# A gated cross-attention block and two attention layers on eight cores: the first stage laid out anew

## The chip, the cores and the metric

The program runs on the eight cores of one Trainium2 chip, each with its own TensorE (PE), VectorE (DVE), ScalarE (ACT), GpSimd (POOL) and SyncE (SP, which here only issues DMAs). No core talks to another. The metric is the device time of the slowest core in microseconds (us). Two runs of the kernel before took 153.78 and 167.75 us, median 160.77; the execution that was profiled took 154.96 us.

## The reference

Per batch element b (4 of them, 256 rows of x and 256 rows of context, width 256, fp32):

```
a   = layer_norm(ctx) * gamma + beta                      # gated attention, 16 heads of 16
out = softmax((x Wq^T)(a Wk^T)^T / 4, masked) (a Wv^T)
x   = x + tanh(gate) * (out Wo^T)
for i in 1, 2:                                            # 16 heads of 128, context NOT normalised
    h  = layer_norm(x)
    kh = ctx wk_i + bk_i, one bias key appended per head; vh = ctx wv_i + bv_i, one bias value appended
    x  = x + softmax((h wq_i + bq_i) kh^T / sqrt(128)) vh wo_i + bo_i
x   = x + gelu(layer_norm(x) w_fc1 + b_fc1) w_fc2 + b_fc2
```

The keys and values of both layers depend on the context and the weights alone, so they can be projected at any time, also while the gated attention runs.

## The kernel before, in words

A core owns 128 rows of x of one batch element and all 256 rows of its context. Fp32 operands of the large products are split in two fp32r parts, "high" (a copy rounded by ACT) and "low" (the rest, a subtraction), and a product is three passes (`three_passes`, L267 to L269). The weights come from HBM by quads of four heads (512 KB each for wq, wk, wv, wo), eight quads for the two layers, in two buffers per kind. ACT makes the high parts (`splits_hi`, L717), POOL the low parts (`splits_lo`, L1081).

The work of the layers goes by pairs of heads, 16 in all. A *key projection* (K, p) is 12 passes of 256 columns for a pair; a *value projection* (V, n, tt) is 6 passes of 512 columns for a quad and half of the context. Both write a bank of `ring`, three PSUM banks that are handed out in a fixed cycle (`projection_order`, `take_bank`): PE waits for the consumer of the item three places earlier. `key_hi` (ACT, L741) and `key_lo` (DVE, L894) empty a key bank, `value_add` (DVE, L887) a value bank.

The gated attention is eight steps k of two heads: `gated_scores` (PE L517), `gated_maxima` (DVE L953), `exponentials` (ACT L726), `normalise` (DVE L875 and L878), `transposes` (PE L502) and `copy_transposed` (ACT L734), then values and output. PE runs them in a pipeline with two steps between scores and transposes. The table `GATED_FILL` says which projections PE does after which step, `END_FILL` which ones at the seams between stages, `STEP_FILL` which ones in the steps of the layers. `ACT_HI` and `POOL_LO` say at which step the halves of a quad's weights are split (step -11 + k in gated step k).

Ahead of step 0 stands the first stage, written out by hand on each engine. PE: ten `keep_warm` products of zeros while the context loads, transposes of the context (L455), of x (L459), of the normalised context (L464), then the gated query product "Q0" (L471), gated keys of half 0 (`gated_keys(0)`, L482), gated value rows (L491), scores of step 0. Each engine executes its own list in order, and so does SP's queue of DMAs. The order of later loads on SP comes from a sorted list of steps; a load waits until both splits of the buffer's former tenant are done, the two halves of `wo` each for their own.

Layer norms: DVE statistics (L855, L858), a square root on ACT (L707, with a table load before and after it, L702), a reciprocal on DVE (L861), then the scaling on DVE (L864). In layer steps DVE also splits `wo` (L918), ahead of `normalise` in its order.

Of the kernel before, what the change touches and what calls it, by code (L numbers as in the profile page):

```python
# [1203 lines left out]
```

## Time and profile before

| | |
|---|---|
| profiled execution | 154.96 us |
| its span, slowest core (core 4) | 153.2 us; the other cores 146.8 to 151.0 |
| time outside the span | 1.76 us |
| PE busy | 143.6 us (94%) |
| DVE, ACT, POOL busy | 67%, 66%, 48% |
| DMA | 23.58 MB, mean 154 GB/s |
| PE clock granted by slice | full, but for 2 of 40 slices (15.3 to 23.0 us) at 0.5 and 0.6 |

A busy share is an average over stages with different limits. The time of the kernel is that of its slowest core, so a cost on one core only counts as far as that core stays the slowest. Times in the rows below are microseconds from the start of that core's span.

### The profile page before, as it was taken

The numbers are of one execution on the slowest core, as the hardware profiler recorded it, in microseconds if no ns is written. First come the engines' busy times: TensorE is split into PE (matmuls) and PEld (weight loads), VectorE is DVE, ScalarE is ACT, GpSimd is POOL, SyncE is SP. The second block draws the span as 40 slices with busy tenths as digits, with TensorE's granted clock in tenths as the row PEclk, the third lists the DMA queues.
The fourth block names the chain that finished last, engine by engine and source line by source line (L and its number), as shares of the span: only waits on it lengthen the run. The fifth ranks groups of instructions, "written<-read, shape, count | busy, mean of one in ns | idle before, by whom it ended". The sixth has DMA issues, their size and how long they took to land.

```text
span 153.2 us, 3307 instructions; the slowest of 8 cores (146.8 to 153.2 us)
## 1 busy us (share of the span) xinstructions
PE 143.6 (94%) x1094; PEld 130.2 (85%) x1094; DVE 103.3 (67%) x325; ACT 101.7 (66%) x276; POOL 74.0 (48%) x81
## 2 busy tenths in 40 slices
PE   7993999999999999999679999999999999999993
PEld 7772778868878999999669989999999999979992
DVE  0753728778656588966098893756998998853471
ACT  3543826998877579879646767565979667636550
POOL 3076564489352049838295990001977966300000
PEclk9999569999999999999999999999999999999999
DMA  5999995299839459995963975004758322000001
GB/s 129 209 282 286 123 237 184 31 146 326 269 86 323 163 157 183 103 348 85 314 241 119 266 306 156 4 0 166 292 85 240 119 64 67 10 0 0 4 0 34
DMA packets 8689, 23.58 MB, mean 154 GB/s; under 512 B 1104, under 2 KB 1488, under 8 KB 8416
## 3 DMA queue, kind: packets, MB, share of 16 engines
q1 hardware_dynamic: 8672, 23.36, 56.1%
q8 instruction: 9, 0.15, 0.4%
q14 instruction: 8, 0.07, 0.2%
HBM read 23.21 MB, written 0.15 MB: 153 GB/s over the span
## 4 chain that ended last, share of the span: by engine, by line
PE 57%; DMA 11%; ACT 10%; DVE 8%; issue 7%; POOL 5%; SPq 2%; ACTq 0%; DVEq 0%
PE ring L267 7%; DMA wo_raw<-wo 7%; PE ring L268 7%; PE ring L269 7%; PE ring L431 6%; PE a_ps L593 6%; ACT pr L726 5%; PE pt_ps L502 5%; DVE pr L878 3%; DMA bv_s<-bv_rows 3%; PE ring L675 2%; PE o_ps L267 2%; PE o_ps L268 2%; PE o_ps L269 2%; PE sc L445 2%
## 5 line engine op out<-in xcount | busy, mean ns | idle before, releaser
L1089 POOL TENSOR_TENSOR woL<-wo_raw,woH 128x512 fp32r<-128x512 f32 x15 | 19.2, 1283 | 30.0 <-DVE woH L918 30.0
L1081 POOL TENSOR_TENSOR wvL<-wv_raw,wvH 128x512 fp32r<-128x512 f32 x15 | 19.5, 1310 | 11.6 <-ACT wvH L717 11.6
L1081 POOL TENSOR_TENSOR wkL<-wk_raw,wkH 128x512 fp32r<-128x512 f32 x16 | 20.6, 1309 | 7.4 <-ACT wkH L717 7.2
L878 DVE TENSOR_SCALAR_CACHE_REDUCE pr<-pr,rs 128x256 f32<-128x256 f32 x48 | 21.1, 477 | 0.8
L734 ACT ACTIVATE pt<-pt_ps 128x512 f32<-128x512 f32 x24 | 14.3, 594 | 8.0 <-PE pt_ps L502 7.8
L267 PE MATMUL ring<-ctxH,wkH 128*128 128x256 f32 x64 | 19.1, 298 | 0.0
L502 PE MATMUL pt_ps<-ident,pr 128*128 128x128 f32 x96 | 15.5, 285 | 3.0 <-DVE pr L878 2.6
L268 PE MATMUL ring<-ctxL,wkH 128*128 128x256 f32 x64 | 17.9, 279 | 0.0
L269 PE MATMUL ring<-ctxH,wkL 128*128 128x256 f32 x64 | 17.9, 279 | 0.0
L726 ACT ACTIVATE pr<-sc,nb 128x257 f32<-128x257 f32 x32 | 14.9, 475 | 4.4 <-DVE nb L871 4.1
L431 PE MATMUL ring<-hT,wq_raw 128*128 128x128 f32 x128 | 17.0, 275 | 0.0
L502 PEld LDWEIGHTS pt_ps<-ident,pr 128*128 128x128 f32 x96 | 11.1, 145 | 6.0 <-DVE pr L878 5.0
L894 DVE SCALAR_TENSOR_TENSOR kL<-ring,kH 128x512 fp32r<-128x512 f32 x16 | 11.0, 688 | 7.6 <-ACT kH L741 7.5
L593 PE MATMUL a_ps<-pt,v 128*128 128x128 f32 x120 | 16.0, 276 | 0.0
L431 PEld LDWEIGHTS ring<-hT,wq_raw 128*128 128x128 f32 x128 | 15.7, 191 | 0.2
L761 ACT ACTIVATE aH<-a_ps,prm 128x128 fp32r<-128x128 f32 x30 | 9.4, 365 | 8.6 <-PE a_ps L593 8.5
L593 PEld LDWEIGHTS a_ps<-pt,v 128*128 128x128 f32 x120 | 14.7, 191 | 0.3 <-issue 0.2
L267 PE MATMUL ring<-wvH,ctxH 128*128 128x512 f32 x32 | 14.9, 465 | 0.0
L268 PE MATMUL ring<-wvL,ctxH 128*128 128x512 f32 x32 | 13.4, 420 | 0.0
L269 PE MATMUL ring<-wvH,ctxL 128*128 128x512 f32 x32 | 13.3, 417 | 0.0
L911 DVE SCALAR_TENSOR_TENSOR aL<-a_ps,prm,aH 128x128 fp32r<-128x128 f32 x30 | 9.1, 344 | 4.7 <-ACT aH L761 4.7
L887 DVE TENSOR_TENSOR v<-ring,beta 128x512 f32<-128x512 f32 x16 | 10.9, 685 | 2.0 <-PE ring L269 2.0
(129 smaller groups left out, 377.0 us busy)
## 6 DMA issues: line engine op xcount, KB each, us to landing
wv_raw<-wv SPq DMA_DIRECT2D x8, 512.0 KB, 7.7
wk_raw<-wk SPq DMA_DIRECT2D x8, 512.0 KB, 7.0
wq_raw<-wq SPq DMA_DIRECT2D x8, 512.0 KB, 7.4
wo_raw<-wo SPq DMA_DIRECT2D x16, 256.0 KB, 5.2
beta<-beta_rows SPq DMA_DIRECT2D x8, 256.0 KB, 7.6
w_s<-w SPq DMA_DIRECT2D x2, 1024.0 KB, 7.7
w0o_s<-w0o SPq DMA_DIRECT2D x1, 512.0 KB, 6.5
rows_b<-out_rows SPq DMA_DIRECT2D x1, 384.0 KB, 10.0
```

The source lines that it names most:

```text
L267: pe.matmul(dst, lhs[0], rhs[0], start=first, stop=False)
L268: pe.matmul(dst, lhs[0], rhs[1], start=False, stop=False)
L269: return pe.matmul(dst, lhs[1], rhs[0], start=False, stop=last)
L431: mm = pe.matmul(dst[:, h * P:(h + 1) * P], wq_raw[:, n % 2, c:c + HD], hT[:, kt, :], start=kt == 0, stop=kt == KT - 1)
L502: mm = pe.transpose(pt_ps[:, c:c + P], pr[:, s % 2, h, tt * P:(tt + 1) * P], ident[:, :])
L593: mm = pe.matmul(heads_bank(p, h), v[:, n % VSLOTS, tt, hh * HD:(hh + 1) * HD], pt[:, (G0 + p) % PT_SLOTS, (h * TT + tt) * P:(h * TT + tt ...
L726: e = act.activation(pr[:, s % 2, h, 0:width], src[:, h, 0:width], ACT.Exp, bias=nb[:, s % 2, h:h + 1], scale=scale, accum_out=sm[:, s % 2 ...
L734: act.activation(pt[:, s % PT_SLOTS, :], pt_ps[:, :], ACT.Copy).then_inc(pt_cp, 1)
L878: t = dve.tensor_scalar(pr[:, s % 2, h, 0:SEQ], pr[:, s % 2, h, 0:SEQ], rs[:, s % 2, h:h + 1], None, ALU.mult, ALU.add, accum_out=told[:, ...
L894: dve.scalar_tensor_tensor(kL[:, n % VSLOTS, hh:hh + 2, 0:SEQ], ring_bank((K, p))[:, :].rearrange("p (h t) -> p h t", h=2), SCALE, as_f32( ...
L1081: pool.tensor_tensor(half(flat(lo[:, n % WSLOTS]), h), half(raw[:, n % 2, :], h), as_f32(half(flat(hi[:, n % WSLOTS]), h)), ALU.subtract). ...
L1089: pool.tensor_tensor(half(flat(woL[:, n % 2]), h), half(wo_raw[:, :], h), as_f32(half(flat(woH[:, n % 2]), h)), ALU.subtract).then_inc(wo_ ...
```

## The change

- `WARM_UP` falls from 10 to 5; two `keep_warm` products each are put after the transposes of the context and after those of x. At the end of the program 4 become 2.
- The ring cycle gets (K, 0) between LN0 and K0. PE projects key pair 0 between Q0 and `gated_keys(0)`, pair 1 after the scores of step 0, pair 2 after those of step 1. `GATED_FILL` now holds K1 to K5 beside five value projections (before: K0 to K3 beside five); two key projections fewer stand in the first layer (`STEP_FILL` 2 and 4 are empty). A fifth slot for keys (`KSLOTS`) makes room.
- Key weights are split by pairs of heads, not by row halves of the quad, so a pair can be projected when its half is ready. The first two key quads are loaded as two pairs each. The order of SP's first loads changes, with key pair 0 second; the parameters, the two bias rows and the mask are issued by ACT. The bias rows are laid on 128 partitions of 32 elements (before 8 of 512).
- Layer norm: DVE adds eps, POOL raises to the power -0.5; ACT's square root stays for the last norm only. That one is scaled, transposed and shifted by halves.
- DVE makes the low part of the context ahead of the normalised context. The copy of x^T moves from DVE to ACT. One half of V0's low weights moves from DVE to POOL.

```diff
-WARM_UP = 10
+WARM_UP = 5
+KSLOTS = 5
-GATED_FILL = {1: [(V, 0, 0)], 2: [(V, 0, 1)], 3: [(K, 0)], 4: [(K, 1)], 5: [(V, 1, 0)], 6: [(V, 1, 1)], 7: [(K, 2)],
-              8: [(K, 3)], 9: [(V, 2, 0)]}
+GATED_FILL = {0: [(K, 1)], 1: [(K, 2)], 2: [(K, 3)], 3: [(V, 0, 0)], 4: [(V, 0, 1)], 5: [(V, 1, 0)], 6: [(V, 1, 1)],
+              7: [(K, 4)], 8: [(K, 5)], 9: [(V, 2, 0)]}
 STEP_FILL = {
-    0: [(K, 6)], 1: [(K, 7)], 2: [(K, 8)], 3: [], 4: [(K, 9)], 5: [(V, 4, 0)], 6: [(V, 4, 1)], 7: [(V, 5, 0)],
+    0: [(K, 8)], 1: [(K, 9)], 2: [], 3: [], 4: [], 5: [(V, 4, 0)], 6: [(V, 4, 1)], 7: [(V, 5, 0)],
...
-ACT_HI = {-12: [(V, 0, 0), (V, 0, 1)], -10: [(K, 0, 0), (K, 0, 1)], -9: [(V, 1, 0)], -8: [(V, 1, 1)],
-          -7: [(K, 1, 0), (K, 1, 1)], -6: [(V, 2, 0), (V, 2, 1)], -5: [(K, 2, 0), (K, 2, 1)],
+SPLITS = {-12: [(K, 0, 0), (K, 0, 1)], -11: [(K, 1, 0)], -10: [(K, 1, 1)], -9: [(V, 0, 0), (V, 0, 1)],
+          -8: [(V, 1, 0)], -7: [(V, 1, 1)], -6: [(K, 2, 0), (K, 2, 1)], -5: [(V, 2, 0)], -4: [(V, 2, 1)],
+          -3: [(V, 3, 0), (V, 3, 1)], -2: [(K, 3, 0), (K, 3, 1)], -1: [(K, 4, 0), (K, 4, 1)],
...
-    order = ["Q0", "LN0", "K0"]
+    order = ["Q0", "LN0", (K, 0), "K0"]
...
             sp.dma_start(flat(c_rows[:, :, :]), ctx_rows).then_inc(d_crows, 16)
+            load_wk_pair(0, 0)
+            sp.dma_start(x[:, :], x_rows).then_inc(d_x, 16)
             sp.dma_start(flat(w0q_s[:, :, :]), w0q).then_inc(d_w0q, 16)
-            sp.dma_start(x[:, :], x_rows).then_inc(d_x, 16)
-            sp.dma_start(prm[:, :], cols).then_inc(d_prm, 16)
             sp.dma_start(flat(w0k_s[:, :, :]), w0k).then_inc(d_w0k, 16)
-            sp.dma_start(mask8[:, :], mask_rows).then_inc(d_mask, 16)
-            sp.dma_start(flat(bv_s[:, :, :]), bv_rows).then_inc(d_bv, 16)
+            load_wk_pair(0, 1)
             sp.dma_start(flat(w0v_s[:, :, :]), w0v).then_inc(d_w0v, 16)
+            sp.wait_ge(beta_done, 1)
...
+            keep_warm(2)
             pe.wait_ge(d_x, 16)
...
+            pe.wait_ge(c_lo, 1)
+            project_k(0)
             gated_keys(0)
             gated_rows()
...
-            load_table(ACT.Sqrt, 0)
-            norm_deviation(0)
             load_table(ACT.Exp, 1)
+            act.dma_start(prm[:, :], cols).then_inc(d_prm, 16)
+            for i in range(2):
+                act.dma_start(bv_s[:, i, :], bass.AP(tensor=bv_rows.tensor, offset=bv_rows.offset + i * QW, ap=[
+                    [2 * QW, QUADS], [BW, QW // BW], [1, BW]])).then_inc(d_bv, 16)
+            act.dma_start(mask8[:, :], mask_rows).then_inc(d_mask, 16)
...
+            def norm_power(i, tiles):
+                pool.wait_ge(ln_ve_in, i + 1)
+                pool.tensor_tensor(ln_rstd[:, 0:tiles], ln_ve[:, 0:tiles], neg_half[:, 0:tiles],
+                                   ALU.pow).then_inc(ln_rs, 1)
```

How the lists move, at the places on which the prediction rests. First PE from the gated keys of half 0 to the first fill. In these rows `a_ps<-w0v_s,anT` are the gated value rows, `sc<-` the gated scores, `ring<-ctxH,wkH` and the two after it passes of a key projection, `ring<-wvH,ctxH` of a value projection. Before:

```order
L482 MATMUL ring<-anT,w0k_s 128x256 x2
L491 MATMUL a_ps<-w0v_s,anT 128x256 x4
L517 MATMUL sc<-k0H,q0mH 128x256 x2
L517 MATMUL sc<-k0L,q0mH 128x256 x2
L517 MATMUL sc<-k0H,q0mL 128x256 x2
L482 MATMUL ring<-anT,w0k_s 128x256 x2
L517 MATMUL sc<-k0H,q0mH 128x256 x2
L517 MATMUL sc<-k0L,q0mH 128x256 x2
L517 MATMUL sc<-k0H,q0mL 128x256 x2
L267 MATMUL ring<-wvH,ctxH 128x512
```

Now:

```order
L264 MATMUL ring<-ctxH,wkH 128x256
L265 MATMUL ring<-ctxL,wkH 128x256
L266 MATMUL ring<-ctxH,wkL 128x256
L494 MATMUL ring<-anT,w0k_s 128x256 x2
L503 MATMUL a_ps<-w0v_s,anT 128x256 x4
L529 MATMUL sc<-k0H,q0mH 128x256 x2
L529 MATMUL sc<-k0L,q0mH 128x256 x2
L529 MATMUL sc<-k0H,q0mL 128x256 x2
L264 MATMUL ring<-ctxH,wkH 128x256
L265 MATMUL ring<-ctxL,wkH 128x256
L266 MATMUL ring<-ctxH,wkL 128x256
```

The first three rows are the last of key pair 0, the last three the first of pair 1; the second half of the gated keys, which stood right after the scores of step 0, now comes after pair 1.

Second DVE at the head, where `c_n` is the normalised context and `ctxL` the low part of the context. Before:

```order
L855 BN_STATS ln_st<-c_rows 128x6 x2
L858 BN_AGGR ln_mv<-ln_st 128x2 x2
L861 RECIPROCAL ln_rstd<-ln_sd 128x2
L864 TENSOR_SCALAR c_n<-c_rows,ln_mv,ln_rstd 128x256 x2
L963 COPY xt<-sc 128x256
L966 TENSOR_SCALAR anT<-pt_ps,prm 128x256
L969 TENSOR_TENSOR ctxL<-o_ps,ctxH 128x512
```

Now:

```order
L880 BN_STATS ln_st<-c_rows 128x6 x2
L883 BN_AGGR ln_mv<-ln_st 128x2 x2
L888 TENSOR_SCALAR ln_ve<-ln_mv 128x2
L994 TENSOR_TENSOR ctxL<-o_ps,ctxH 128x512
L893 TENSOR_SCALAR c_n<-c_rows,ln_mv,ln_rstd 128x256 x2
L999 TENSOR_SCALAR anT<-pt_ps,prm 128x256
```

The low part of the context is put ahead of the normalised one, which waits for it.

Third ACT from the exponentials of step 0 to those of step 2; `pt<-pt_ps` is the copy of step 0's transposes. Before:

```order
L726 ACTIVATE pr,sm<-s,nb 128x256 x2
L698 ACTIVATE k0H<-ring 128x256
L717 ACTIVATE wkH<-wk_raw 128x512 x2
L726 ACTIVATE pr,sm<-s,nb 128x256 x2
L734 ACTIVATE pt<-pt_ps 128x512
L717 ACTIVATE wvH<-wv_raw 128x512
L726 ACTIVATE pr,sm<-s,nb 128x256 x2
```

Now:

```order
L746 ACTIVATE pr,sm<-s,nb 128x256 x2
L714 ACTIVATE k0H<-ring 128x256
L761 ACTIVATE kH<-ring 128x2x256
L736 ACTIVATE wkH<-wk_raw 128x2x256
L746 ACTIVATE pr,sm<-s,nb 128x256 x2
L754 ACTIVATE pt<-pt_ps 128x512
L761 ACTIVATE kH<-ring 128x2x256
L736 ACTIVATE wvH<-wv_raw 128x512 x2
L746 ACTIVATE pr,sm<-s,nb 128x256 x2
```

Both halves of value quad 0 are now rounded here, behind two more key copies; before they were rounded ahead of step 0.

## Rows read from the trace of the kernel before

**Rows 1.** The cores: span and mean granted clock of one of them.

```profile
core 0: 150.4 us, clock 1.000
```

**Rows 2.** Timeline of PE, core 4: start, us, engine, line, operation, count, [idle before <-releaser].

```profile
1.04 4.19 PE L445 MATMUL sc<-zero 128*128 128x128 f32 x20 [1.04 <-DVE eps L960]
5.07 0.60 PE L455 MATMUL o_ps<-ident,c_rows 128*128 128x128 f32 x4
6.98 1.16 PE L471 MATMUL ring<-xt,w0q_s 128*128 128x128 f32 x8
8.32 1.10 PE L482 MATMUL ring<-anT,w0k_s 128*128 128x256 f32 x4 [0.18 <-ACT anT L693]
...
11.53 0.28 PE L517 MATMUL sc<-k0H,q0mL 32*128 32x256 f32 x2
...
15.29 0.58 PE L517 MATMUL sc<-k0H,q0mH 32*128 32x256 f32 x2 [2.42 <-DVE nb L953]
```

**Rows 3.** Windows of five us, core 4: busy time of PE, PEld, DVE, ACT, POOL, PEclk, DMA.

```profile
15.00:20.00 5.00, 4.71 (x17) 3.80 (x18) 3.97 (x18) 3.38 (x11) 3.21 (x3) 0.50 0.95 160
```

**Rows 4.** Timeline of DVE, core 0: first maxima, x of both seams.

```profile
14.62 0.42 DVE L953 CUSTOM_DVE_ANT_0 s<-sc,maskb 128x256 f32<-128x256 f32 x1
43.51 0.47 DVE L997 SCALAR_TENSOR_TENSOR x<-o_ps,prm,x 128x256 f32<-128x256 f32 x1
92.87 0.42 DVE L1002 TENSOR_TENSOR x<-o_ps,xb 128x256 f32<-128x256 f32 x1
```

**Rows 5.** Timeline of DVE, core 4: the same three places.

```profile
14.47 0.41 DVE L953 CUSTOM_DVE_ANT_0 s<-sc,maskb 128x256 f32<-128x256 f32 x1
45.74 0.47 DVE L997 SCALAR_TENSOR_TENSOR x<-o_ps,prm,x 128x256 f32<-128x256 f32 x1
96.56 0.42 DVE L1002 TENSOR_TENSOR x<-o_ps,xb 128x256 f32<-128x256 f32 x1
```

**Rows 6.** Timeline of DVE, core 2: x of both seams.

```profile
42.29 0.48 DVE L997 SCALAR_TENSOR_TENSOR x<-o_ps,prm,x 128x256 f32<-128x256 f32 x1
90.30 0.42 DVE L1002 TENSOR_TENSOR x<-o_ps,xb 128x256 f32<-128x256 f32 x1
```

**Rows 7.** The chain that ended last, core 4: one piece in the first layer.

```profile
65.10 11.12 DMA wo_raw<-wo
```

**Rows 8.** Timeline of DVE, core 4, first fifteen us.

```profile
4.26 0.75 DVE L855 BATCH_NORM_STATS2 ln_st<-c_rows 128x6 f32<-128x256 f32 x2 [3.27 <-DMA c_rows<-ctx_rows]
...
5.86 0.73 DVE L864 TENSOR_SCALAR c_n<-c_rows,ln_mv,ln_rstd 128x256 f32<-128x256 f32 x2
...
7.75 0.69 DVE L969 TENSOR_TENSOR ctxL<-o_ps,ctxH 128x512 fp32r<-128x512 f32 x1
9.05 0.87 DVE L933 SCALAR_TENSOR_TENSOR q0mL<-ring,prm,q0mH 128x256 fp32r<-128x256 f32 x2 [0.61 <-ACT q0mH L780]
...
13.86 0.69 DVE L975 TENSOR_TENSOR wvL<-wv_raw,wvH 128x512 fp32r<-128x512 f32 x1 [3.56 <-ACT wvH L717]
```

**Rows 9.** Timeline of ACT and POOL, core 4, 7 to 10 us.

```profile
7.14 0.58 ACT L776 ACTIVATE ctxH<-o_ps 128x512 fp32r<-128x512 f32 x1
...
8.68 1.26 POOL L1097 TENSOR_TENSOR beta_s<-bv_s 8x512 f32<-8x512 f32 x1 [6.26 <-DMA bv_s<-bv_rows]
```

**Rows 10.** Timeline of PE, core 4: first pass of a key projection, first product after it.

```profile
48.31 0.36 PE L267 MATMUL ring<-ctxH,wkH 128*128 128x256 f32 x1
...
49.80 1.05 PE L431 MATMUL ring<-hT,wq_raw 128*128 128x128 f32 x8
```

**Rows 11.** Timeline of ACT and POOL, core 4: one gated step that splits both halves.

```profile
30.71 0.59 ACT L734 ACTIVATE pt<-pt_ps 128x512 f32<-128x512 f32 x1
...
31.66 1.16 ACT L717 ACTIVATE wvH<-wv_raw 128x512 fp32r<-128x512 f32 x2
...
32.38 2.54 POOL L1081 TENSOR_TENSOR wvL<-wv_raw,wvH 128x512 fp32r<-128x512 f32 x2 [0.45 <-ACT wvH L717]
```

**Rows 12.** Timeline of PE, core 4, tail: the last warm-up products.

```profile
142.99 1.06 PE L445 MATMUL sc<-zero 128*128 128x128 f32 x8
```

More of the change, by code:

```diff
@@ L48 @@
 QUADS = LAYERS * HEADS // QUAD
+BW = QUADS * QW // P
 LQ = HEADS // QUAD
@@ L223, in build_program @@
         d_bv, d_rows_out = sem("d_bv"), sem("d_rows_out")
+        d_wk_pair = [[sem(f"d_wk{n}_pair{h}") for h in range(2)] for n in range(2)]
         d_wo = [sem(f"d_wo{h}") for h in range(2)]
@@ L664, in _ @@
             keep_warm(9)
-            norm_transposes(NORMS - 1)
-            keep_warm(4)
+            for kt in range(KT):
+                pe.wait_ge(ln_xn, TT + NORMS - 1 + kt)
+                pe.transpose((pt_ps, a_ps)[kt][:, 0:P], xn[:, kt * P:(kt + 1) * P], ident[:, :]).then_inc(ln_tr, 1)
+            keep_warm(2)
             pe.wait_ge(d_w1, 16)
@@ L960, in _ @@
             dve.memset(eps[:, :], EPS).then_inc(consts, 1)
-            norm(0, [c_rows[:, t, :] for t in range(TT)], [c_n[:, t, :] for t in range(TT)], 0)
-            dve.wait_ge(x_tr, 1)
-            dve.tensor_copy(flat(xt[:, :, :]), sc[:, 1, 0:KT * P]).then_inc(x_cp, 1)
+            dve.wait_ge(d_crows, 16)
+            norm_stats([c_rows[:, t, :] for t in range(TT)], 0)
+            norm_variance(0, TT, TT)
+            dve.wait_ge(c_hi, 1)
+            dve.tensor_tensor(flat(ctxL[:, :, :]), o_ps[:, :], as_f32(flat(ctxH[:, :, :])),
+                              ALU.subtract).then_inc(c_lo, 1)
+            norm_scale(0, [c_rows[:, t, :] for t in range(TT)], [c_n[:, t, :] for t in range(TT)])
             dve.wait_ge(d_prm, 16)
@@ L967, in _ @@
                               prm[:, C_LN + KT + 1:C_LN + KT + 2], ALU.mult, ALU.add).then_inc(ln_aff, 1)
-            dve.wait_ge(c_hi, 1)
-            dve.tensor_tensor(flat(ctxL[:, :, :]), o_ps[:, :], as_f32(flat(ctxH[:, :, :])),
-                              ALU.subtract).then_inc(c_lo, 1)
             mask_queries()
+            key_lo(0)
             gated_keys_lo(0)
-            dve.wait_ge(wv_hi[0], 1)
-            dve.tensor_tensor(half(flat(wvL[:, 0]), 0), half(wv_raw[:, 0, :], 0), as_f32(half(flat(wvH[:, 0]), 0)),
-                              ALU.subtract).then_inc(wv_lo[0], 1)
             dve.wait_ge(mask_ready, 1)
@@ L1076, in splits_lo @@
             def splits_lo(step):
-                for kind, n, h in POOL_LO.get(step, []):
+                for kind, n, h in SPLITS.get(step, []):
                     raw, hi, lo, ready, done = {
@@ L1116, in _ @@
                     pool.wait_ge(kb_lo, 1)
-                    for n in range(VSLOTS):
+                    for n in range(KSLOTS):
                         key_bias(n)
+            norm_power(1, 1)
             pool.wait_ge(d_rows, 16)
```

160 lines of the change are left out of this document (95 added, 65 removed).

## The prediction, made before the changed kernel was run

> **What bounds the kernel now.** I read the cores first: the slowest one is the time, and even a core that runs at full clock throughout takes 150.4 us [rows 1]. Then PE's first stage on core 4, product by product [rows 2], and the clock granted there [rows 3]; then three marks on DVE, the first maxima of the gated attention and the two updates of x that end it and the first layer [rows 4 to 6]; then the chain of waits [rows 7]; last DVE, ACT and POOL beside PE's first stage [rows 8, 9], and the durations of what the change moves [rows 10 to 12].
>
> Three things are to be seen. First, PE waits 2.42 us at the second gated step for the first maxima [rows 2]: its scores had ended at 11.53 + 0.28 = 11.81, but DVE has the low part of a value weight ahead of the maxima in its order, and waited 3.56 us for ACT's high part [rows 8], so they started at 14.47 [rows 5]. After that wait the clock of core 4 is at 0.50, the lower of the two levels (1.2 of 2.4 GHz) [rows 3]; core 0 kept 1.000 [rows 1]. From first maxima to the first x core 0 takes 43.51 - 14.62 = 28.89 us [rows 4], core 4 45.74 - 14.47 = 31.27 [rows 5]: the lower clock costs 2.4. Second, beyond this point PE has something to do nearly all the time, so work taken off it counts in full, and work given to it costs in full. Third, the first layer takes 48.01 us on core 2 [rows 6], 49.36 on core 0 and 50.82 on core 4. The chain on core 4 runs through a load of wo with 11.12 us in it [rows 7]; I read the 1.35 and 2.81 us above core 2 as waiting for late loads of wo.
>
> **The first stage.** The context lands at about 4.3 [rows 8], but its transposes start at 5.07, since ten warm-ups of two passes (4.19/20 = 0.21 each) run to 5.23 [rows 2]; five end near 3.1. So transposes 4.3 to 4.9, ctxH 0.58 [rows 9] and ctxL 0.69 [rows 8] to about 6.3. The normalised context c_n now stands behind ctxL on DVE: 6.3 + 0.73 = 7.05 instead of 6.59 [rows 8], 0.46 later. Q0 started 0.39 behind the end of c_n, so 7.44 instead of 6.98, and q0mL ends as before 2.94 behind Q0's start (9.05 + 0.87 - 6.98) [rows 2, 8]: 10.38. The four warm-ups put in between cost nothing, as PE waits for c_n there. Key pair 0, 12 passes in 49.80 - 48.31 = 1.49 us [rows 10], stands at 8.60 to 10.09, inside the wait for q0mL, if its low weights are there: POOL needs 2.54/2 = 1.27 per half [rows 11] and the bias rows first; with those an estimated 2 us earlier than 8.68 [rows 9], which the new layout and queue are to give, it ends near 8.3. From gated keys to the end of the scores it was 11.81 - 8.32 = 3.49 [rows 2]: 10.43 to 13.92, the maxima at 13.96, with no value weight ahead of them any more. **-0.5 on core 4, -0.66 on core 0** [rows 4, 5]. That is little, as the wait that ended at 14.47 is exchanged for work.
>
> The power on POOL has no row. Below it cannot gain more than the square root and reciprocal it replaces; above, POOL's row nearest in kind, a tensor_tensor of 8x512, took 1.26 [rows 9]. At the first norm it has cover, as c_n waits for ctxL till 6.3 and the statistics end by 5.9. At the two seams it stands against what it replaces, with projections for PE beside it. I take 0 (a 128x2 operand is far smaller than 512 columns), with up to +2.4 over all at 1.26. The issues of DMAs by ACT fall in its idle time: 0; without cover they would move ctxH, and with it c_n, one for one.
>
> **From the first maxima to x.** One more projection stands here (five key pairs where there were four): +1.49 [rows 10]. The gated keys of half 1, which PE did before the maxima, now come after: +1.10 [rows 2]. K3 takes the bank that DVE's low part of the gated keys frees, which stands in DVE's order behind the normalisation and a key copy: between 0 and 0.58 + 0.69 = 1.27 [rows 8, 9], the middle, +0.65. The first value projection, V(0,0), waits for low weights that are split in the same step: POOL ends its two halves 32.38 + 2.54 - 30.71 = 4.21 behind the copy of the transposes [rows 11], PE comes round in about 28.89/9 = 3.2 [rows 4]: +1.0. The transposes of step 0 wait behind another key copy on ACT (0 to 0.58): +0.5. Against these stand waits that the new fills cover, between 0 and the 2.42 seen [rows 2]; on an undisturbed core part of that wait was already spent ahead of the maxima, so I take half, -1.15. Sum 1.49 + 1.10 + 0.65 + 1.0 + 0.5 - 1.15 = **+3.6 on core 0**. On core 4 the 2.4 of the lower clock is given back, as PE has key pair 1 to do where it waited: **+1.2**.
>
> **The first layer.** Two key projections fewer where PE has no gap: **-3.0** (2 x 1.49). wo: two keys' loads are out of its way earlier, but steps without fill reach wo about 3 us sooner. Between nothing and the whole excess I take half: **-1.4 on core 4** (of 2.81), **-0.7 on core 0** (of 1.35). **Tail**: four of eight warm-up passes go, 1.06/2 = 0.53 [rows 12]; between 0 and that, with the halved norm, **-0.4**.
>
> **Sum.** The profiled execution took 154.96, its span 153.2, so 1.76 lie outside. Core 4: 154.96 - 0.5 + 1.2 - 3.0 - 1.4 - 0.4 = 150.9. Core 0: 150.4 - 0.66 + 3.6 - 3.0 - 0.7 - 0.4 = 149.2, with 1.76 151.0. The cores draw level, and **151.0** is the forecast. Note what it consists of: on core 0 first stage and shift together come to nothing, and the gain on the slowest core is the clock, the loads of wo and the tail. The profiled execution stands 3.6% below the median of the two runs, 160.77, which lie 14 us apart; I forecast for executions like the profiled one and the lower run (153.78), mean 154.4. A measurement here tells about 2% from no change: 151.3 and 157.5.
>
> **Rivals.** (a) *No new waits.* The wait of V(0,0) and that for the bank (1.65) don't come about and the whole of the wo excess goes (1.4 more on core 4, 0.65 on core 0). Core 0 then gives 151.0 - 1.65 - 0.65 = 148.7, core 4 150.9 - 1.65 - 1.4 = 147.9; the slower, 148.7. For it: DVE and ACT are busy two thirds of the span. Against: the row of POOL's split. Chance 0.16.
>
> (b) *The bias rows land no earlier from the second queue.* They are added at 8.68 as before [rows 9], POOL's first key half ends at 8.68 + 0.3 + 1.27 = 10.25, key pair 0 runs 10.25 to 11.75 and the gated keys come 1.3 later: 152.3. For it: POOL waited 6.26 us for that load with the queues already shared. Against: it stood late in SP's list. Chance 0.10. The Trainium skill ("Trainium Kernel Development and Optimization", Key Constraints) says of DMAs issued from SP, ACT and POOL that they share the same 16 engines, and that "issuing from several engines concurrently only saves the sequencer's issue time"; by that this part of the change would give 152.3. No run here shows it yet.
>
> (c) *Loads of wo set the pace of the first layer*, as the 11.12 us piece suggests [rows 7]: the two key projections taken out only lengthen waits, 3.0 more: 154.0. For it: wo's wait is in the chain of the slowest core. Against: core 2 took 48.01 with the same loads. Chance 0.18.
>
> (d) *The clock, on the other side.* With five warm-ups PE is idle from about 3.1 to 4.3, and again around the norm; the clock may be at the lower level through the first stage, as it was on core 4 after an idle time of 2.42 [rows 2, 3]. PE work on the path up to the first maxima is about 0.60 (transposes of the context) + 0.6 (of c_n, as many) + 1.16 + 3.49 = 5.9 us [rows 2]; at half clock it doubles, and some 0.9 of the 5.9 falls into PE's waits for c_n and q0mL: +5.0, on 151.0 **156.0**, slower than 154.4 from about 4 us of such work on, and if it lasts to the third gated step, 159 to 160. For: rows 3. Against: the first products of the program ran at 0.21, as at full clock, with nothing ahead of them, and the idle times are shorter than 2.42. Chance 0.12, three quarters of it beyond 157.5. The Trainium skill ("TensorE: Matmul & The Clock Gate", Part 1: The HAM clock gate) holds that "the default state is throttled, and activity releases the throttle", which speaks for fewer warm-ups being dearer and would give 156.0. The 0.50 after the wait agrees; the first products at 0.21 do not.
>
> **How the numbers follow.** The forecast has 0.44; its terms' bounds spread it from 149 to 153, some 0.28 below 151.3. With (a) 0.16: faster by over 2% 0.44. Slower by over 2%: 0.09, from (d). The rest, 0.47, is the forecast's upper part, (b), (c) and the mild part of (d). The range goes from 148.0, the core of (a), to 154.9, which takes in (b) and (c); (d) and the edge of (a) are left out. Cases of both signs hold no more than 0.12 against it.
>
> **What would show it.** First maxima near 14.0 on all cores; key pair 0 done before q0mL; V(0,0) waiting for POOL's wvL, by about 1 us; x of the first seam near 46.5; 45 to 47 us from there to the second x, and less waiting for DMA at the wo splits; granted clock full in the first 25 us; the power on POOL well below 1.26. It is wrong if x comes at 44 or 49, if the first layer stays at 48 or above, or if the lower clock appears.

## The result, and the profile after

The changed kernel takes 158.99 us (median of 11 runs), the kernel before 154.31 in the same comparison; the ratio is **1.031, 95% interval 1.027 to 1.035**. It is slower; 151.0 was forecast, with a range to 154.9. In some executions of either kernel one die, or one core, falls behind: ratios, and the medians of the table below, are over the executions without that, the two medians here over all. The profiled execution took 158.52 us, with a span of 156.7.

The slowest core of the changed kernel, as [rows 1]; then three pieces of the chain that ended last, core 5 (start, us, what):

```profile
core 5: 156.7 us, clock 1.000
```

```profile
1.87 7.33 DMA x<-x_rows
...
49.83 5.00 POOL wkL L1116 x4
...
72.78 7.06 DMA wo_raw<-wo
```

The slowest core is no longer one with a low mean clock. The chain has two pieces that the chain before did not: x itself, 7.33 us from issue to landing, and four low splits of key weights on POOL. A load of wo is still in it, 7.06 us of it where it was 11.12 on core 4 before [rows 7].

PE's first stage on core 5, to be read against [rows 2]:

```profile
1.05 2.50 PE L454 MATMUL sc<-zero 128*128 128x128 f32 x10 [1.05 <-DVE eps L989]
3.84 1.09 PE L464 MATMUL o_ps<-ident,c_rows 128*128 128x128 f32 x4 [0.29 <-DMA c_rows<-ctx_rows]
...
9.24 0.69 PE L469 MATMUL sc<-ident,x 128*128 128x128 f32 x2 [3.45 <-DMA x<-x_rows]
9.72 1.06 PE L454 MATMUL sc<-zero 128*128 128x128 f32 x4
10.58 0.42 PE L475 MATMUL ring<-ident,c_n 128*128 128x128 f32 x1
10.79 0.42 PE L475 MATMUL pt_ps<-ident,c_n 128*128 128x128 f32 x1
...
11.43 1.91 PE L482 MATMUL ring<-xt,w0q_s 128*128 128x128 f32 x8
...
15.19 1.13 PE L494 MATMUL ring<-anT,w0k_s 128*128 128x256 f32 x4 [0.24 <-DVE q0mL L962]
```

The context starts early, as intended. But PE then waits 3.45 us for x, whose transposes stand ahead of those of c_n, ready since about 6.9. The two `keep_warm` products that the change put behind the transposes of x come next and hold those of c_n from 9.72 to 10.58, another 0.86 us. Q0 starts at 11.43 instead of 7.44. The passes there start 0.21 us apart (10.58, 10.79) and Q0 takes 1.91 us; before, Q0 took 1.16 [rows 2].

The marks on DVE, core 5, against [rows 4, 5]:

```profile
18.75 0.42 DVE L982 CUSTOM_DVE_ANT_0 s<-sc,maskb 128x256 f32<-128x256 f32 x1 [1.56 <-PE sc L529]
...
51.61 0.48 DVE L1024 SCALAR_TENSOR_TENSOR x<-o_ps,prm,x 128x256 f32<-128x256 f32 x1
...
100.11 0.42 DVE L1029 TENSOR_TENSOR x<-o_ps,xb 128x256 f32<-128x256 f32 x1
```

First maxima at 17.4 to 19.0 on the eight cores, 13.4 to 14.7 before.

The first seam, core 2 (timeline of POOL, DVE and PE):

```profile
48.44 5.01 POOL L1116 TENSOR_TENSOR wkL<-wk_raw,wkH 128x512 fp32r<-128x512 f32 x4
53.43 0.54 POOL L1130 TENSOR_TENSOR ln_rstd<-ln_ve,neg_half 128x1 f32<-128x1 f32 x1
54.01 0.41 DVE L893 TENSOR_SCALAR xn<-x,ln_mv,ln_rstd 128x256 f32<-128x256 f32 x1 [2.40 <-POOL ln_rstd L1130]
54.47 0.44 PE L407 MATMUL pt_ps<-ident,xn 128*128 128x128 f32 x2 [1.63 <-DVE xn L893]
```

The power takes 0.54 us, but stands on POOL behind 5.01 us of key splits; DVE waits 2.40 us for it and PE 1.63. Before, PE had no wait there.

### The profile page after: what moved, and what is told of

Its sections match the earlier page's. It is cut to its first block, busy times and chain, and to the rows that moved or that the text cites. A ratio compares the mean times of both kernels' runs of the same rounds, so it can differ in the third digit from the quotient of the medians.

```text
span 156.7 us, 3288 instructions; the slowest of 8 cores (153.7 to 156.7 us)
## 1 busy us (share of the span) xinstructions
PE 143.2 (91%) x1088; PEld 129.3 (83%) x1088; DVE 102.2 (65%) x324; ACT 94.5 (60%) x264; POOL 74.5 (48%) x85
## 4 chain that ended last, share of the span: by engine, by line
PE 58%; POOL 10%; DMA 9%; ACT 8%; DVE 8%; issue 5%; SPq 1%; ACTq 0%; DVEq 0%
PE ring L440 6%; PE ring L264 6%; PE a_ps L607 6%; PE ring L266 6%; PE ring L265 6%; POOL wvL L1116 5%; DMA x<-x_rows 5%; PE pt_ps L514 5%; DMA wo_raw<-wo 5%; ACT pr L746 3%; POOL wkL L1116 3%; DVE pr L907 3%; PE ring L691 2%; PE o_ps L264 2%; PE sc L454 2%
## 5 line engine op out<-in xcount | busy, mean ns | idle before, releaser
L1116 POOL TENSOR_TENSOR wvL<-wv_raw,wvH 128x512 fp32r<-128x512 f32 x16 | 20.7, 1308 | 14.2 <-ACT wvH L736 14.2
L1116 POOL TENSOR_TENSOR wkL<-wk_raw,wkH 128x512 fp32r<-128x512 f32 x14 | 18.2, 1319 | 7.6 <-ACT wkH L736 7.6
L266 PE MATMUL ring<-ctxH,wkL 128*128 128x256 f32 x64 | 17.9, 280 | 0.0
L746 ACT ACTIVATE pr<-sc,nb 128x257 f32<-128x257 f32 x32 | 14.9, 476 | 3.7 <-DVE nb L900 3.3
L264 PE MATMUL ring<-wvH,ctxH 128*128 128x512 f32 x32 | 13.8, 431 | 1.7 <-POOL wvL L1116 1.7
L607 PEld LDWEIGHTS a_ps<-pt,v 128*128 128x128 f32 x120 | 14.7, 191 | 0.3 <-issue 0.2
L761 ACT ACTIVATE kH<-ring 128x512 fp32r<-128x512 f32 x16 | 9.6, 597 | 8.6 <-PE ring L266 8.6
L514 PEld LDWEIGHTS pt_ps<-ident,pr 128*128 128x128 f32 x96 | 10.6, 141 | 4.9 <-DVE pr L907 3.8
L746 ACT ACTIVATE pr<-s,nb 128x256 f32<-128x256 f32 x16 | 8.0, 502 | 8.6 <-DVE nb L982 8.6
L264 PEld LDWEIGHTS ring<-ctxH,wkH 128*128 128x128 f32 x64 | 12.2, 191 | 0.8 <-DVE k0L L967 0.5
L265 PE MATMUL ring<-wvL,ctxH 128*128 128x512 f32 x32 | 12.6, 395 | 0.0
## 6 DMA issues: line engine op xcount, KB each, us to landing
w0o_s<-w0o SPq DMA_DIRECT2D x1, 512.0 KB, 10.5
```

Of the source, the lines that this page charges most:

```text
L264: pe.matmul(dst, lhs[0], rhs[0], start=first, stop=False)
L265: pe.matmul(dst, lhs[0], rhs[1], start=False, stop=False)
L266: return pe.matmul(dst, lhs[1], rhs[0], start=False, stop=last)
L514: mm = pe.transpose(pt_ps[:, c:c + P], pr[:, s % 2, h, tt * P:(tt + 1) * P], ident[:, :])
L607: mm = pe.matmul(heads_bank(p, h), v[:, n % VSLOTS, tt, hh * HD:(hh + 1) * HD], pt[:, (G0 + p) % PT_SLOTS, (h * TT + tt) * P:(h * TT + tt ...
L746: e = act.activation(pr[:, s % 2, h, 0:width], src[:, h, 0:width], ACT.Exp, bias=nb[:, s % 2, h:h + 1], scale=scale, accum_out=sm[:, s % 2 ...
```

## The experiments

Ratios are against the kernel before on the same chip; the kernels of one group shared a chip, so their medians compare within the group. The table gives, from the traces, the spread over the eight cores of first maxima (T), T to the first x, first x to second (L0), and the medians in us; the change itself stands first.

| kernel | T | T to x | L0 | us | ratio [interval] |
|---|---|---|---|---|---|
| before | 13.4-14.7 | 28.9-31.3 | 48.0-50.8 | 154.12 | 1 |
| changed | 17.4-19.0 | 32.9 | 47.1-48.8 | 158.88 | 1.031 [1.027, 1.035] |
| e1_order | 16.0-17.9 | 32.9-34.0 | 47.1-50.6 | 158.89 | 1.036 [1.027, 1.046] |
| e2_sp_small | 16.6-21.0 | 32.9-34.3 | 47.1-49.1 | 158.72 | 1.036 [1.024, 1.048] |
| e3_layout8 | 16.7-18.4 | 32.9 | 47.0-49.6 | 159.71 | 1.042 [1.027, 1.057] |
| e4_warm10 | 14.9-17.5 | 32.9 | 47.1-48.4 | 156.67 | 1.023 [1.006, 1.040] |
| e5_head10 | 15.4-19.6 | 32.8-34.4 | 47.1-48.7 | 157.54 | 1.032 [1.027, 1.036] |
| e6_power | 16.6-18.8 | 32.9 | 46.3-48.2 | 157.54 | 1.031 [1.028, 1.035] |
| e7_bias | 15.3-18.3 | 32.9-34.1 | 47.1-49.3 | 157.09 | 1.028 [1.025, 1.031] |
| e8_all | 15.2-19.6 | 32.9-34.1 | 46.4-47.7 | 156.29 | 1.024 [1.021, 1.028] |
| e9_k0_late | 13.8-17.4 | 32.4 | 45.3-47.7 | 153.52 | 1.004 [0.997, 1.011] |
| e10_port | 16.4-18.8 | 32.9 | 45.3-46.6 | 156.51 | 1.013 [1.003, 1.023] |
| e11_before_max | 11.6-13.5 | 29.4-32.5 | 48.0-49.6 | 151.63 | 0.982 [0.971, 0.993] |
| e12_before_warm5 | 13.4-15.5 | 28.9-31.4 | 48.0-49.2 | 152.55 | 0.986 [0.974, 0.997] |
| e13_loads | 12.3-13.4 | 32.4-33.9 | 46.0-48.1 | 152.81 | 0.999 [0.995, 1.003] |
| e14_loads_sp | 12.4-13.4 | 32.4-38.1 | 45.4-47.4 | 152.86 | 0.998 [0.993, 1.004] |
| e15_loads_warm5 | 11.8-14.5 | 32.4-33.9 | 45.4-47.8 | 152.65 | 0.999 [0.993, 1.005] |
| e16_beta | 12.2-13.4 | 32.4-34.5 | 45.4-47.0 | 151.80 | 0.990 [0.984, 0.995] |
| e17_before_max5 | 11.5-12.6 | 29.6-31.2 | 48.0-50.2 | 152.11 | 0.993 [0.990, 0.997] |

**First group: what makes the first stage late.** Four single edits of the changed kernel.

```diff
 e1_order, SP's list
-load_wk_pair(0, 0); x; w0q
+w0q; x; load_wk_pair(0, 0)
 e2_sp_small
-act.dma_start(prm), (bv_s) x2, (mask8)
+sp.dma_start of the same: prm behind x, mask8 and bv_s behind w0k
 e3_layout8
-bv_s [128, 2, 32], two loads
+bv_s [8, 2, 512], one load
 e4_warm10
-WARM_UP = 5
+WARM_UP = 10
```

> Only the order of the first loads on SP's queue is undone: gated query weight and x ahead of key pair 0, as before the change (the small loads stay on ACT). Theory 1 (x is late, 9.2 us instead of 5.8, because 256 KB of key weights stand ahead of it, and PE's transposes of x stand ahead of those of the normalised context): x lands near 6, Q0 starts near 7.5 instead of 11.4, first maxima near 15 instead of 18.7, time 154.5 to 155.5, ratio to before near 1.005. Theory 2 (560 small packets on ACT's queue hold back SP's queue on the shared engines): x still lands after 7.5, first maxima after 16.5, time 156.5 or more. Theory 3 (the lower clock after fewer warm-ups is what costs): time 157 to 158, as the clock still falls in the first stage.

> Only the second queue is undone: the parameters, the bias rows (in their new layout) and the mask are issued by SP at the places of before. Theory 1 (order): x lands no earlier than 8, time within 1 us of the changed kernel (158 to 159). Theory 2 (second queue): x lands by 7, first maxima by 16.5, time 156 to 156.5. Theory 3 (clock): 158 to 159.

> The second queue stays, but the bias rows have the layout of before: one load of 8 partitions x 1024 instead of two loads of 128 partitions x 32 (POOL's subtraction again 8 x 512). Theory 1: time 158 to 160 (POOL's subtraction 1.26 instead of 0.25 us). Theory 2, if it is the 128-byte packets of the bias rows that clog: x lands by 7.5 and the time is 156.5 to 157.5. Theory 3: 158 to 159.

> Ten warm-up products again instead of five; all else of the change stays. Theory 1 and 2: PE still waits for x until 9, the clock falls in that wait just the same, time 158 to 159.5, no gain. Theory 3 (fewer warm-ups let the clock fall): granted clock full through the first 20 us, transposes and Q0 at full speed, time 156.5 to 157.

No theory held alone. With the order restored x came in time (its transposes at 5.9 to 6.7), yet Q0 only at 9.3 to 10.3; first maxima come some 1.2 us earlier, but L0 reaches 50.6 on the slowest core, and the time is the same. ACT and PE of e1_order, core 4:

```profile
9.21 0.63 ACT L799 ACTIVATE wkH<-wk_raw 128x512 fp32r<-128x512 f32 x1 [3.15 <-DMA wk_raw<-wk]
9.75 0.36 ACT L802 ACTIVATE xt<-sc 128x256 f32<-128x256 f32 x1
10.17 2.07 PE L482 MATMUL ring<-xt,w0q_s 128*128 128x128 f32 x8 [1.71 <-ACT xt L802]
```

The change had moved the copy of x^T from DVE to ACT, behind the rounding of key pair 0, which waits for its load: one late load was exchanged for another. Ten warm-ups won about 2 us against the other three kernels of the group. PE of e4_warm10, core 5:

```profile
8.07 0.44 PE L469 MATMUL sc<-ident,x 128*128 128x128 f32 x2 [1.64 <-DMA x<-x_rows]
...
8.79 0.27 PE L475 MATMUL ring<-ident,c_n 128*128 128x128 f32 x1
8.90 0.27 PE L475 MATMUL pt_ps<-ident,c_n 128*128 128x128 f32 x1
...
9.23 1.06 PE L482 MATMUL ring<-xt,w0q_s 128*128 128x128 f32 x8
11.62 0.36 PE L264 MATMUL ring<-ctxH,wkH 128*128 128x256 f32 x1 [1.33 <-POOL wkL L1143]
```

The same passes are now 0.11 apart and Q0 takes 1.06. The last row is rival (b) of the prediction: key pair 0 waits for POOL, which waits for the bias rows till 10.01 on this core. The layout of the bias rows is not what delays x (6.5 us to landing in e3_layout8), but it is what delays the bias rows themselves. POOL's subtraction of them on core 5, in the changed kernel and then in e3_layout8, where the rows lie in `wq_raw`:

```profile
10.14 0.25 POOL L1141 TENSOR_TENSOR beta_s<-bv_s 128x32 f32<-128x32 f32 x1 [4.29 <-DMA bv_s<-bv_rows]
...
7.37 1.25 POOL L1140 TENSOR_TENSOR wq_raw<-wq_raw 8x512 f32<-8x512 f32 x1 [1.21 <-DMA wq_raw<-bv_rows]
```

Over the cores it starts at 9.0 to 10.5 with the new layout and its two loads, and at 5.6 to 7.4 with the old one in one load, both on ACT's queue; before the change, from SP, at 7.6 to 8.9. So the queue gave about what was forecast, and the layout or its second load, which no run parts, took it back and more. The time of e3_layout8 doesn't show it, as Q0 waits for x there, too.

How long x took from issue to landing (means of eight cores) separates order from queue: 3.6 us before; 7.1 in the changed kernel and 6.1 to 6.5 in the five other kernels with its loads; 5.4 with pair 0 ahead but SP alone (e2_sp_small); 4.3 to 4.8 with the order restored and the second queue kept (seven kernels); 3.6 with both restored (e14_loads_sp). Key pair 0 ahead costs about 1.8, the second queue about 1 us.

The Trainium skill ("Trainium Kernel Development and Optimization", Key Constraints) has the queues of all issuing engines share the DMA engines and interleave. These landings agree: what the second queue brought sooner (on core 5 the parameters land 2.9 us after issue, 4.8 before; the bias rows in the old layout) x paid for on the first.

**Second group: mending what the first showed.** e5_head10 is e4_warm10 with the order of e1_order and the copy of x^T ahead of the rounding on ACT; e7_bias is e4_warm10 with the subtraction of the bias rows behind the mask on POOL, and on SP what waits for it behind the next three loads; e6_power changes the seam alone; e8_all has all of them.

```diff
 e5_head10, ACT
-wkH pair 0; xt
+xt; wkH pair 0
 e6_power, POOL
-wkL K3, K3, K4, K4; norm_power(1)
+wkL K3, K3; norm_power(1); wkL K4, K4
 e7_bias, POOL
-beta_s; wkL pair 0; mask
+wkL pair 0; mask; beta_s
```

> Three things of the first stage undone together: ten warm-ups, gated query weight and x loaded ahead of key pair 0, and on ACT the copy of x^T ahead of the rounding of key pair 0 (which waited for that load while Q0 waited for the copy). Theory A (late x, then the copy held behind a late key load, and PE at its lower clock): Q0 starts at 7.5 to 8.2 on all cores, PE passes of a transpose 0.11 us apart; the next wait is key pair 0, whose low weights come after the bias rows near 9.5 to 11, so gated keys start at 12 to 12.5 and first maxima at 14.8 to 15.5: 155 to 156, about 1 us below ten warm-ups alone. Rival B (ten warm-ups are all there is to win in the first stage): 156.5 to 157, like ten warm-ups alone.

> The changed kernel with one edit: the power of the first seam's norm stands on POOL ahead of the last two key splits instead of behind them. Theory A (the power takes 0.55 us, but waits in POOL's order behind splits of 1.25 us each, and PE idles 1.65 us for it at the seam): that idle time goes, 157 to 157.5, 1.6 below the changed kernel. Rival B (the last key split, now later, is late for the second key projection of the seam, or another wait takes the place): no gain, 158.3 to 159.

> Ten warm-ups, and on POOL the subtraction of the bias rows moved behind the low split of key pair 0 and the mask (on SP the wait for it moves behind the next weight loads). Theory A (key pair 0 waits for POOL, POOL for the late bias rows): against ten warm-ups alone the wait of PE ahead of key pair 0 (1.33 us on core 5) goes, first maxima about 1 us earlier on the cores where the bias rows were late, 155.5 to 156. Rival B (the first maxima are set by x alone): no change against ten warm-ups alone, 156.5 to 157.

> The edits of the three other kernels of this group together. Theory A: first maxima near 14 (as the prediction had them), x of the first seam near 47, second x near 92.5 to 93.5, time 150.5 to 152, faster than before the change by 1.5 to 2.5%. Rival B (what is gained in the first stage is given back at the loads of wo or at value pair 0): 153 to 154.5.

In e5_head10 Q0 starts at 7.7 to 8.8, as expected, but key pair 0 only at 10.4 to 11.9: its weights now land later, and the gated keys stand behind it. Theory A had the mechanism, and missed the spread (T to 19.6). In e7_bias the wait for POOL goes, as theory A had it: on six cores key pair 0 starts 0.8 us behind Q0 and the gated keys 2.9 to 3.0, when q0mL is done (2.9 to 3.8 in e4_warm10). But x still sets Q0, and the time is near rival B's 156.5 to 157. e8_all fell short of both its theories, for the same reason as e5_head10: key pair 0 starts between 10.3 and 13.0, core by core, and T follows it.

e6_power shows no gain in its ratio; in the trace L0 falls by 0.8 us on the cores without another wait (46.3 for 47.1), half of what was expected. Its seam, core 2:

```profile
51.30 0.56 POOL L1130 TENSOR_TENSOR ln_rstd<-ln_ve,neg_half 128x1 f32<-128x1 f32 x1 [0.68 <-DVE ln_ve L888]
51.83 2.57 POOL L1116 TENSOR_TENSOR wkL<-wk_raw,wkH 128x512 fp32r<-128x512 f32 x2
51.89 1.36 DVE L893 TENSOR_SCALAR xn<-x,ln_mv,ln_rstd 128x256 f32<-128x256 f32 x1 [0.67 <-POOL ln_rstd L1130]
53.30 0.44 PE L407 MATMUL pt_ps<-ident,xn 128*128 128x128 f32 x2 [0.85 <-DVE xn L893]
```

The power is early, but the scaling of x takes 1.36 us instead of 0.41 (1.35 or 1.36 on all eight cores); it ends about when the first of POOL's two splits does.

**Third group: key pair 0 off the path, the seam, and the kernel before.**

```diff
 e9_k0_late = e8_all and e10_port, and
-PE: key pair 0; gated_keys(0); rows; scores(0); K1; gated_keys(1); scores(1)
+PE: gated_keys(0); rows; scores(0); gated_keys(1); K0; K1; scores(1)
-SPLITS -10: K1b  -9: V0a, V0b  -8: V1a  -7: V1b
+SPLITS -10: K1b, V0a  -9: V0b, V1a  -8: V1b
... (the key copies of ACT and DVE follow PE's order)
 e10_port = e6_power and, on POOL
 norm_power(1)
+pool.wait_ge(ln_xn, TT + 1)
 e11_before_max, in the kernel before
-DVE: wvL V0a; maxima(0)       ACT: kbH; wvH V0     POOL: kbL; wvL V0b
+DVE: maxima(0); wvL V0a       ACT: wvH V0; kbH     POOL: wvL V0b; kbL
 e12_before_warm5, in the kernel before
-WARM_UP = 10
+WARM_UP = 5
```

> The combined kernel (ten warm-ups, x and its weight first, copy of x^T ahead, bias rows behind) with three more edits: key pair 0 stands after the scores of step 0 and the second half of the gated keys instead of ahead of the gated keys, the splits of value quads 0 and 1 one step earlier, and POOL lets the scaling of the first seam's norm finish before its next key split. Theory A (key pair 0 ahead of the gated keys puts the landing of its weights on the path, core by core): first maxima at 13.8 to 14.5 on all cores, not 15.2 to 19.5; from there to x 32.9 + 1.5 - 1.7, near 32.7; first layer near 45.5; spans of all cores within 2 us of each other, time 150 to 152. Rival B (the loads of the first stage only show up later, at key pair 0 or value pair 0): 153 to 156.

> As the kernel with the power of the first seam's norm put earlier, but POOL starts its next key split only after DVE has scaled x. Theory A (the scaling of x took 1.35 instead of 0.41 us because it cannot run beside a subtraction on POOL): the scaling is 0.41 again, PE's wait at the seam (0.85) goes, first layer 45.5 to 45.7 instead of 46.4 on cores with no other wait, time 156.5 to 157. Rival B (the scaling is slow for another reason, as reading what POOL has just written): still 1.35, no gain, 157.5.

> The kernel before, with the order of three engines around the first maxima changed and nothing else: DVE takes the first maxima ahead of the low part of value quad 0, ACT rounds that quad ahead of the key biases, POOL splits it ahead of the key biases' low part. Theory A (in the kernel before, the wait at the second gated step, and the lower clock after it, came from DVE's order): first maxima at 12.4 to 13 instead of 13.4 to 14.7, PE's wait at the second step under 1 us, clock full on all cores, time 151 to 152.5, ratio to before 0.975 to 0.99. Rival B (the mask or value pair 0 takes the place of the wait): 153.5 to 154.5.

> The kernel before with five warm-up products instead of ten. Theory A (ten products are about what brings PE to its higher clock, and five leave the transposes, Q0 and the gated keys at the lower one): transposes of the context spaced 0.21 instead of 0.11 us, gated keys 1 to 2 us later; part of that is hidden behind POOL's and DVE's chain to the first maxima, so 154.5 to 156. Rival B (x is at hand early in this kernel, so no clock is lost): 153.5 to 154.5.

The seam of e10_port, core 2:

```profile
51.96 0.55 POOL L1130 TENSOR_TENSOR ln_rstd<-ln_ve,neg_half 128x1 f32<-128x1 f32 x1 [0.69 <-DVE ln_ve L888]
52.55 0.41 DVE L893 TENSOR_SCALAR xn<-x,ln_mv,ln_rstd 128x256 f32<-128x256 f32 x1 [0.67 <-POOL ln_rstd L1130]
53.01 0.44 PE L407 MATMUL pt_ps<-ident,xn 128*128 128x128 f32 x2
53.04 2.52 POOL L1116 TENSOR_TENSOR wkL<-wk_raw,wkH 128x512 fp32r<-128x512 f32 x2 [0.53 <-DVE xn L893]
```

With POOL quiet the scaling is 0.41 again, PE does not wait, and L0 falls to 45.3 on the best cores: the two key projections taken out now count (48.0 before, -2.7). The Trainium skill ("SBUF — State Buffer", Who interferes with whom) says that tensor_scalar on VectorE can use a port pair shared with GpSimd, and that whichever comes second then waits for the other's whole instruction; 1.36 beside POOL's subtraction against 0.41 without it agrees.

e9_k0_late was expected at 150 to 152 and gave 153.5. The part of theory A on T to x (32.4) held on all cores, the one on L0 (45.3 to 45.5) on six, the one on T on three. This kernel also holds the edit of e10_port, so its ratio alone doesn't price the place of key pair 0; the columns do: L0 is what e10_port gives, and T falls from 15.2-19.6 in e8_all to 13.8-17.4. On core 2 PE now waits for the next load:

```profile
13.06 3.54 PE L503 MATMUL a_ps<-w0v_s,anT 128*128 128x256 f32 x8 [2.13 <-DMA w0v_s<-w0v]
```

e11_before_max, DVE and PE of core 4:

```profile
11.84 0.42 DVE L953 CUSTOM_DVE_ANT_0 s<-sc,maskb 128x256 f32<-128x256 f32 x1 [1.56 <-PE sc L517]
...
12.67 0.38 PE L517 MATMUL sc<-k0H,q0mH 32*128 32x256 f32 x2
...
14.13 0.47 PE L267 MATMUL ring<-wvH,ctxH 128*128 128x512 f32 x1 [0.84 <-DVE wvL L977]
```

The wait of 2.42 us [rows 2] is gone; 0.84 of it comes back at value pair 0. So that wait came from three lists of instructions, not from PE. T and the time came about as theory A had them; the full clock on all cores didn't, as core 3 stands at 0.50 from 16 to 20 us and takes 32.5 from T to x. In e12_before_warm5 rival B was right in the time, against my expectation. But not in its reason: Q0 takes 1.50 to 1.95 us on seven of eight cores (1.16 on all before), so the passes are slower there, and theory A had that. First maxima are at 13.4 to 15.5 all the same, against 13.4 to 14.7: in this kernel they wait for DVE's list anyway [rows 8]. Its ratio below 1 rests on few runs, and I draw no gain from it.

**Fourth group: what was left of the first stage.** e13_loads is e9_k0_late with key pair 0 behind all gated weights.

```diff
 e13_loads
-SP: w0q; x; key pair 0; w0k; key pair 1; w0v     ACT: xt; wkH 0; ...; wkH 1; k0H   POOL: wkL 0; mask
+SP: w0q; x; w0k; w0v; key pair 0; key pair 1     ACT: xt; ...; k0H; wkH 0; wkH 1   POOL: mask; wkL 0
 e14_loads_sp = e13_loads, the small loads on SP as in e2_sp_small
 e15_loads_warm5 = e13_loads, WARM_UP = 5
 e16_beta = e13_loads
-BETA_AT = {2: -5, 3: -3, ...
+BETA_AT = {2: -8, 3: -5, ...
 e17_before_max5 = e11_before_max
```

> As the kernel with key pair 0 behind the scores of step 0, but key pair 0's weights are also loaded behind all weights of the gated attention, rounded by ACT behind the high part of the gated keys and split by POOL behind the mask. Theory A (what still spreads the first maxima over 13.8 to 17.4 us is the gated key and value weights landing behind 512 KB of key weights): first maxima at 13 to 14 on all cores, first layer 45.4 to 46.5, time 149.5 to 151, ratio to before 0.97 to 0.98. Rival B (key pair 0 is now late itself, and its wait costs what the maxima gain): from maxima to x 34 or more, 152 to 153.5.

> As the kernel with all gated weights ahead of key pair 0, but the parameters, the mask and the bias rows are issued by SP at their places of before instead of by ACT. Theory A (the second queue only moves when transfers are issued, all share the same engines): first maxima within 0.5 us, same time within 1%. Rival B (the small packets of the second queue hold back the large loads): first maxima 0.5 to 1.5 us earlier, 0.5 to 1.5 us faster. Rival C (mask and bias rows behind the weights of SP's queue come late): first maxima later by 1 us or more.

> As the kernel with all gated weights ahead of key pair 0, with five warm-up products instead of ten. Theory A (fewer warm-ups cost only where PE then waits for a load; here x is on time): the same time within 1%, as in the kernel before with five. Rival B (fewer warm-ups cost in this first stage, whatever the loads): 1.5 to 2.5 us more.

> As the kernel with all gated weights ahead of key pair 0, with the rows that value quads 2 and 3 add loaded at the places in SP's list that they had before the change. Theory A (with the first stage and the norm mended, what is left are loads that the change moved back in SP's list: value quad 3 waits for its rows at the seam and PE 1.4 to 1.6 us with it): that wait goes, first layer 45.4 to 46.5 on all cores, time 151 to 152, ratio to before near 0.985 to 0.99. Rival B (the loads of wo then take its place): 152.5 to 153.

> The kernel before with the first maxima ahead of the low part of value quad 0 once more, in more rounds. Theory A: ratio to before 0.98 to 0.99 as in the first three rounds, clear of 1. Rival B (those rounds were luck): ratio 0.995 to 1.005.

The spread is gone. DVE of e13_loads, core 2 (17.37 in the changed kernel):

```profile
13.26 0.42 DVE L980 CUSTOM_DVE_ANT_0 s<-sc,maskb 128x256 f32<-128x256 f32 x1 [1.35 <-PE sc L529]
```

First maxima came as theory A had them, or earlier. The time was 152.8, not 149.5 to 151. PE of its slowest core, 6, shows where the rest went, at the seam and in the first layer:

```profile
52.61 1.16 PE L440 MATMUL ring<-hT,wq_raw 128*128 128x128 f32 x8 [1.55 <-DVE v L914]
76.03 0.66 PE L514 MATMUL pt_ps<-ident,pr 128*128 128x128 f32 x4 [0.75 <-DVE pr L905]
```

DVE's value add had waited 2.71 us for the rows of a value quad, which the change loads later. e16_beta puts these loads back: that wait is gone, L0 is at most 47.0 instead of 48.1, the time 151.8 us, as its theory A had it; only L0 misses its 46.5 on some cores, as on core 6 DVE then waits 1.87 us for a load of wo and PE 1.39 for DVE. The second queue (e14_loads_sp) makes x 1 us later here, but T is the same, as PE waits for c_n anyway; the warm-ups (e15_loads_warm5) make no difference to the time that its interval would show. They do to the cores: on four of them Q0 takes 1.34 to 1.91 us and T is 13.6 to 14.5, on the other four Q0 takes 1.06 as with ten and T is 11.8 to 12.5. In five rounds the kernel before with only the order around the first maxima gave 0.993, less of a gain than in three rounds and between its two theories, but clear of 1. Both **e16_beta (0.990) and e17_before_max5 (0.993) beat both kernels**, the one before by 1% or less; their intervals overlap, so neither is shown to be the better.

## Why the prediction was wrong, step by step

Core 0 adds up exactly: 150.4 + 3.43 (T) + 4.00 (T to x) - 2.22 (L0) - 1.31 (from there to the end) = 154.3. Forecast were -0.66, +3.6, -3.7 and -0.4; that the last came to more is luck, as core 0 took 1 us longer behind the second x before than six of the others (57.6 against 56.6) and no longer does. The slowest core, 5, is 2.4 above core 0: 0.7 of it in T, 1.4 in L0. Four steps failed, the first two and the last of them in the first stage.

**Q0 0.39 us behind c_n.** The step that failed first. The sum followed the context through its edits and left out the other operand of Q0. x stands behind key pair 0 on SP, its transposes ahead of those of c_n on PE, its copy behind a load on ACT; each of the three could be read from the diff, and none was costed. The four warm-ups put in between were taken at nothing, "as PE waits for c_n there": it waits for x, and the two behind the transposes of x stand on the path for 0.86 us, by the rows above; no run takes them out. On core 5 gated keys start at 15.19, not 10.43: of the 4.76, about 2.6 is x, 0.86 these warm-ups (together they put the transposes of c_n at 10.58 instead of some 7.1), the rest, 1.3, the slower passes up to q0mL. e1_order and e5_head10 show that each repair uncovers the next late load; the T of e9_k0_late and e13_loads, 13.8-17.4 and 12.3-13.4, that the plan paid for key pair 0 itself standing, with its load, its rounding and its split, ahead of the gated attention's own.

**"At 0.21, as at full clock".** The argument against rival (d) misread [rows 2]. Warm-ups at the program's start take 0.21 per pass; the same product at the end takes 1.06/8 = 0.13 [rows 12]. So the first ones run at the lower level, and the ten ended about when PE reached the higher one (the transposes of the context behind them are 0.11 apart on four cores, 0.21 on the other four). I had both rows and did not divide the second. The slower passes of (d) came true on all cores: Q0 takes 1.72 to 1.92 us, and 1.06 on six of eight with ten warm-ups. What they cost is some 2 us (e4_warm10), not 5.0, and they end ahead of the scores of step 0; that 158.99 is near the 159 to 160 of the longer form of (d), which had them last to the third gated step, is luck: x and the power are no part of it. Nor do slower passes always reach the time: in e12_before_warm5 and e15_loads_warm5 they are there on seven and on four cores, and the time doesn't show them.

The granted clock of core 4 in the changed kernel, in windows (columns as [rows 3]), agrees with the passes from 8 us on; before 6 us it reads 1.00, though the passes are 0.21 apart there as well:

```profile
6.00:8.00 2.00, 0.00 (x0) 0.00 (x0) 0.47 (x2) 0.00 (x0) 0.00 (x0) 0.91 0.75 200
8.00:10.00 2.00, 1.08 (x5) 1.08 (x6) 0.00 (x0) 0.99 (x3) 0.52 (x2) 0.50 0.98 342
...
12.00:14.00 2.00, 2.00 (x11) 2.00 (x11) 0.07 (x1) 0.94 (x3) 0.48 (x2) 0.50 1.16 216
```

The Trainium skill ("TensorE: Matmul & The Clock Gate", Part 1: The HAM clock gate) says "the default state is throttled, and activity releases the throttle". It was cited with the remark that the first products disagree; rightly read, they agree.

**The power at 0.** Its length was bounded well (0.54 to 0.72, against 0 to 1.26), its place not looked at: behind four key splits at the first seam. That is 1.63 us of PE or more on every core (e6_power and e10_port take it back in two steps), and most of why L0 fell by 0.83 on core 2 [rows 6] instead of 3.0.

**The bias rows 2 us earlier.** They came later (10.14 on core 5, 8.89 before). Rival (b) had the late rows, but laid them to the queue; e3_layout8 shows that the queue brings them sooner and the new layout later. It was hidden behind x until e4_warm10 uncovered it.

What held: T to x +4.0 for +3.6 (V(0,0) waits 1.29 for 1.0 in the sum, the bank 0.27 for 0.65, the transposes 0.27 for 0.5, and another 0.43 at V(1,0) that I had not foreseen); the clock given back on core 4 (31.27 to 32.89, forecast 32.5); the end of the program on core 4 (-0.4, as forecast). The wo loads were costed as half of their excess: with the seam mended L0 is 45.3 to 46.6 over the cores, so at most 1.3 of the 2.8 remains.

## What to carry to other kernels

List every operand of the first product that all else waits for, and follow each through every queue that it crosses: the DMA list, then the list of the engine that copies it. An edit that moves new work ahead of a start stage puts that work's load, rounding and split on the start's path too, however much idle PE time there is to hold it. A small instruction on an engine that works through a queue costs what stands in front of it, so look at its neighbours in the order, not at its length.
